# Pattern-row loads on ScalarE's queue, GpSimd's two products swapped, earlier transposes: a three-layer interaction kernel on one core

## The chip, the cores and the metric

The kernel runs on 1 core of one Trainium2 chip. The metric is the device time of one execution in microseconds (us); the median of several runs is quoted. Engines are named as in the profile: PE (TensorE), DVE (VectorE), ACT (ScalarE), POOL (GpSimd) and SP (SyncE, which only issues DMAs here).

## The reference, cut to what matters

For each of 2048 samples, 32 embedding rows of 16 numbers are gathered from 32 tables. Three layers then each form all pairs of a field of the embedding and a field of the layer's input, for each of the 16 columns, and mix them with a weight tensor:

```python
x0 = e                                   # (2048, 32, 16), gathered by ids
xk = x0
for W in (W0, W1, W2):                   # (32, 32, 64), (32, 64, 64), (32, 64, 64)
    xk = relu(einsum('bmd,bhd,mhk->bkd', x0, xk, W))
    outs.append(sum(xk, axis=2))
h = concatenate([concatenate(outs, axis=1), dense_ctx], axis=1)
h = relu(h @ W_top1 + b_top1); h = relu(h @ W_top2 + b_top2); y = h @ W_top3
```

## The kernel before, in words

**Tiles and steps.** The batch is cut into 16 tiles of 128 samples; a tile makes two steps, so there are 32 steps s of 1024 columns (two chunks of 512). A tile starts as 32 indirect gathers on POOL (`gather`, L341) into `emb`. PE transposes it (`transpose`, L471) into the PSUM bank pair `tr`, ACT copies it to `x0t` (`take_x0t`, L606), SP stores it as rows in `rows_dram` (`store_rows`, L213 and L216), and from there SP loads the repeated rows that a step multiplies with: `rep_a` (L228), `rep_b` (L233), 2 MB each per step, and for layer 0 the **partner** rows, called pattern rows here (`load_partner`, L243, seven DMAs, 0.5 MB).

**A step.** A layer's product is an elementwise multiply of the layer's input, held in PSUM by ACT copies, with `rep_a`/`rep_b`, and 64-column matmuls that sum it with the weights. DVE makes most of the products (`product`, L403, two tiles of 512 columns for both chunks at a time, into four `slot` buffers in rotation); POOL makes the rest (`products`, L362): two tiles of layer 1 and four of layer 2. PE sums them into a bank of `acc` (L493).

The layers are staggered. PE and DVE take, in step s, layer 1 of step s, layer 0 of step s + 1, then layer 2 of step s - 1, in that order. DVE's order in a step is: four products of layer 1 with `x_ps`; every second step the sum of `relu01` (L413), every fourth step that of `relu2` (`sum2`, L420, in steps 5, 9, ..., 29); three of layer 1 with `s_ps`; the two products of layer 0 with `tr`, which holds the partner rows; six of layer 2. That is 15 products.

**ACT's order** in step s, written out by hand at L734 to L761: `keep_relu2(s - 2)` (L707, what `sum2` adds up), `show_partner(s + 1)` (L626, partner rows into `tr`), `square` (L636), `show_x(2, s - 1)` (L674), `keep_relu01(0, s)` (L691), `show_s(2, s - 1)` (L681), `keep_x(2, s)` (L653), `keep_s(2, s)` (L665), `keep_x(1, s + 1)`, `keep_s(1, s + 1)`, `show_x(1, s + 1)`, in an even step `take_x0t`, `keep_relu01(1, s)`, `show_s(1, s + 1)`. `show_x(1, s + 1)` opens DVE's next step.

**Where a tile is turned.** `TURN_IN_FIRST` (L37) puts a transpose ahead of a numbered slot of layer 1, `TURN_IN_SECOND` (L38) ahead of slot 4 of layer 2 in the even steps from 4 on. PE waits there for the gathers of the tile.

**POOL's loop** (L375): `products(1, s + 1)`, `products(2, s)`, then 16 gathers. It waits for `keep_s` of the layer in question.

**SP's loop** (L289): in odd steps `load_partner(s + 2)`, in even steps the z stores; then a wait for DVE's fourth product of layer 2, `load_b(s + 1)`; then in an even step `turned_rows` (store rows, load `rep_a`, load partner, store the second rows), in an odd step `load_a(s + 2)`.

After the last step a small network of three matrix products (L577 to L594) ends the kernel.

Of the kernel before, what the change touches and what calls it, by code (L numbers as in the profile page):

```python
# [7 lines left out]
ACT = mybir.ActivationFunctionType  # L8
AX = mybir.AxisListType

P = 128
B, M, D, H = 2048, 32, 16, 64
NLAYER = 3
TILES = B // P
STEPS = 2 * TILES
CH = 512
DC = CH // P
COLS = 2 * CH
QUAD = 32
FB = 8  # L20
WIN = 8
ROWS = P + FB
ROWS_DMAS = 5
DRAM_STEPS = 4
A_TILES = 4
# [8 lines left out]
         1: (("x", 0, 2), ("x", 2, 2), ("x", 4, 2), ("x", 6, 2), ("s", 2, 2), ("s", 4, 2), ("s", 6, 2)),  # L34
         2: (("x", 0, 2), ("x", 2, 2), ("x", 4, 2), ("x", 6, 2), ("s", 0, 2), ("s", 2, 2))}
X_SLOTS = 4
TURN_IN_FIRST = {1: (1, 2), 3: (2, 2)}  # L37
TURN_IN_SECOND = {s: (s // 2 + 1, 4) for s in range(4, STEPS - 2, 2)}  # L38
IDS = 4
F1, F2 = 512, 256  # L40
NB = B // CH
# [27 lines left out]
PARTNER_BLOCKS = tuple((g, lo, hi, shift) for g in range(P // QUAD)  # L69
                       for lo, hi, shift in ((0, g, 0), (g, P // QUAD, 1)) if lo < hi)  # L70
PICKS = ROWS + P
SECOND_TILE_LEAD = 22


def partner_row(p):
# [5 lines left out]
def cin(nc, dense_t, ids, tables, w_top1, b_top1, w_top2, b_top2, w_top3, w0_pair, w0_swap,  # L81
        w0_own, w1, w2, rows_dram, z_dram, out):
    ctx = ExitStack()
    with ctx:
        def sb(name, shape, dt=F32):
            return ctx.enter_context(nc.sbuf_tensor(name, shape, dt))
# [9 lines left out]
        emb = [sb(f"emb{q}", [P, M, D]) for q in range(2)]  # L96
        x0t = sb("x0t", [H, 2, M // FB, P])
        partner = sb("partner", [P, 2, CH])
        squares = sb("squares", [M, 2, CH])
        rep_a = [sb(f"rep_a{n}", [P, A_TILES, COLS]) for n in range(NA)]  # L100
        rep_b = [sb(f"rep_b{n}", [P, B_TILES, COLS]) for n in range(NB_)]
        slots = [sb(f"slot{n}", [P, 2, SLOT_TILES, CH]) for n in range(NSLOT)]
# [31 lines left out]
        partner_total = [16 * len(PARTNER_BLOCKS) * max(0, s - 1) for s in range(STEPS)]  # L134
        fields = [of[0:M, :, :] for of in (x_sb[2], s_sb[2])]
        picks = relu01[0:M, :, :].rearrange("p b d -> p (b d)")[:, 0:PICKS]
        tile_banks = [x_ps, tr]
        mlp_banks = [bank[:, c, :] for bank in (tr, x_ps, s_ps) for c in range(2)]

        ids_in = [sem(f"ids_in{n}") for n in range(IDS)]  # L140
# [53 lines left out]
        def _(sp):  # L194
# [38 lines left out]
                    sp.dma_start(rep_b[s % NB_][:, t:t + n, :], windows(s, A_TILES + t, n))\  # L233
                        .then_inc(rep_b_in[s % NB_][g], 16)

            def load_partner(s):

                sp.wait_ge(rows_stored[s % 2], 16 * ROWS_DMAS * (s // 2 + 1))
                if s > 2:
                    sp.wait_ge(partner_shown, s)  # L240
                    sp.wait_ge(squared, s)
                for g, lo, hi, shift in PARTNER_BLOCKS:
                    sp.dma_start(partner[QUAD * g + FB * lo:QUAD * g + FB * hi, :, :]  # L243
                                 .rearrange("p c n -> p (c n)"), partner_rows(s, lo, hi, shift))\
                        .then_inc(partner_in, 16)

            def turned_rows(i):

                store_rows(2 * i)
                sp.wait_ge(rows_stored[0], 16 * ROWS_DMAS * (i + 1))  # L250
                for g in range(len(GROUPS)):
                    load_a(2 * i, g)
                load_partner(2 * i)
                store_rows(2 * i + 1)

            def store_z01(i):
# [32 lines left out]
            for s in range(1, STEPS - 1):  # L289
                if s in TURN_IN_FIRST:  # L290
                    turned_rows(TURN_IN_FIRST[s][0])
                if s % 2 == 1 and s + 2 < STEPS:
                    load_partner(s + 2)
                if s % 2 == 0:
                    store_z01(s // 2 - 1)
                if s % 4 == 1 and s >= 5:
                    store_z2((s - 5) // 4)
                sp.wait_ge(slot_full, x_slots_end(2, s - 1))
                sp.wait_ge(pool_full[2], s)
                load_b(s + 1)  # L300
                if s in TURN_IN_SECOND:
                    turned_rows(TURN_IN_SECOND[s][0])
                elif s % 2 == 1 and s + 2 < STEPS:
                    for g in range(len(GROUPS)):
                        load_a(s + 2, g)
                if s % 2 == 0 and s // 2 - 1 + IDS < TILES:
                    load_ids(s // 2 - 1 + IDS)
# [23 lines left out]
        @block.gpsimd  # L331
        def _(pool):
            def gather(i, ms):

                pool.wait_ge(ids_in[i % IDS], 16 * (i // IDS + 1))
                if i >= 2:
                    pool.wait_ge(transposed, i - 1)
                if i == 2:
                    pool.wait_ge(fields_turned, 2)
                for m in ms:  # L340
                    nc.gpsimd.indirect_dma_start(  # L341
                        emb[i % 2][:, m, :], None, tables[m][:, :],
                        bass.IndirectOffsetOnAxis(ap=ids_sb[:, i % IDS, m:m + 1], axis=0),
                    ).then_inc(gathered[i % 2], 16)

            def gather_half(n):

                if n < 2 * TILES:
                    gather(n // 2, range(M // 2 * (n % 2), M // 2 * (n % 2 + 1)))

            def products(layer, s):

                t, n = POOL_TILES[layer]
                if layer == 1:
                    pool.wait_ge(rep_a_in[s % NA][0], 16 * (s // NA + 1))
                else:
                    for g in range(len(GROUPS)):
                        pool.wait_ge(rep_b_in[s % NB_][g], 16 * (s // NB_ + 1))
                pool.wait_ge(s_kept[layer], s + 1)
                if s > 0:  # L360
                    pool.wait_ge(pool_used[layer], s)
                nc.gpsimd.tensor_tensor(  # L362
                    pool_prod[layer][:, :, :, :],
                    s_sb[layer][:, :, :].unsqueeze(2).broadcast_to([P, 2, n, CH]),
                    rep_tiles(s, t, n), ALU.mult).then_inc(pool_full[layer], 1)

            nc.gpsimd.memset(ident[:, :], 0.0).then_inc(ident_made, 1)
            pool.wait_ge(ident_made, 1)
            nc.gpsimd.affine_select(out=ident[:, :], in_=ident[:, :], compare_op=ALU.not_equal, fill=1.0,
                                    base=0, pattern=[[-1, P]], channel_multiplier=1).then_inc(ident_made, 1)  # L370
            gather(0, range(M))
            gather(1, range(SECOND_TILE_LEAD))
            products(1, 0)
            gather(1, range(SECOND_TILE_LEAD, M))
            for s in range(STEPS):  # L375
                if s + 1 < STEPS:
                    products(1, s + 1)
                products(2, s)
                gather_half(s + 4)

        @block.vector
# [80 lines left out]
        def _(pe):  # L462
# [17 lines left out]
                                               of[:, 2 * k + half:M * D:D], ident[:, :])  # L480
                last.then_inc(fields_turned, 1)

            def pick(half, at, bank):

                for c in range(2):
                    last = nc.tensor.matmul(bank[:, c, :], picks[:, at:at + P], fields[half][:, c, :],
                                            start=True, stop=True)
                return last

# [18 lines left out]
            def layer_of(layer, s, turn=(None, None), after=0):  # L508
# [3 lines left out]
                first = True  # L512
                if layer == 0:
                    pe.wait_ge(squared, s + 1)
                    pair_tile(bank, w0_own_sb[:, :], squares, True, False)
                    first = False
                for k, (of, t, width) in enumerate(SLOTS[layer]):
                    if k == turn[1]:
# [21 lines left out]
            transpose(0, 0)  # L540
            pe.wait_ge(picks_made, 2 + M // FB * (P // QUAD) + sum(hi - lo for _, lo, hi, shift in PARTNER_BLOCKS if shift))
            pe.wait_ge(fields_kept, 2)
            pick(0, ROWS, s_ps).then_inc(partner_shown, 1)
            pick(0, 0, tile_banks[0]).then_inc(tile_shown, 1)
            pe.wait_ge(x0t_ready, 1)
            pick(0, 1, tile_banks[1]).then_inc(tile_shown, 1)
            turn_fields(1, acc)
            for t in range(2, A_TILES):
                pe.wait_ge(rep_a_in[0][0], 8 * (t - 1))
                pick(0, t, tile_banks[t % 2]).then_inc(tile_shown, 1)  # L550
            pe.wait_ge(fields_kept, 4)
            pe.wait_ge(rep_a_in[0][1], 16)
            pick(1, ROWS, tr).then_inc(partner_shown, 1)
            pe.wait_ge(w0_summed, 1)
            layer_of(0, 0)
            layer_of(0, 1)
# [42 lines left out]
        def _(act):  # L599
# [15 lines left out]
            def keep_tile(t):  # L615

                act.wait_ge(tile_shown, t + 1)
                nc.scalar.activation(rep_a[0][:, t, :], tile_banks[t % 2][:, :, :].rearrange("p c n -> p (c n)"),  # L618
                                     ACT.Copy).then_inc(rep_a_in[0][t // 2], 8)

            def show_partner(s):

# [5 lines left out]
            def square(s):  # L628

                if s < 2:  # L630
                    act.wait_ge(partner_shown, s + 1)
                else:
                    act.wait_ge(partner_in, partner_total[s])
                if s >= 1:
                    act.wait_ge(slot_used, FIRST_SLOT[0, s - 1] + 1)
                nc.scalar.activation(squares[:, :, :], partner_ps[s][0:M, :, :] if s < 2 else partner[0:M, :, :],  # L636
                                     ACT.Square).then_inc(squared, 1)

            def keep_x(layer, s):
# [90 lines left out]
            keep_x(2, 0)  # L730
            take_x0t(1)
            keep_s(2, 0)
            keep_relu01(1, 0)
            for s in range(1, STEPS + 1):  # L734
                if s >= 2:
                    keep_relu2(s - 2)
                if s > 1 and s in TURN_IN_FIRST:
                    take_x0t(TURN_IN_FIRST[s][0])
                if s + 1 < STEPS:
                    show_partner(s + 1)  # L740
                    square(s + 1)
# [6 lines left out]
                    keep_s(2, s)  # L748
                if s + 1 < STEPS:
                    keep_x(1, s + 1)  # L750
                    keep_s(1, s + 1)
                    show_x(1, s + 1, (2, s - 1))
                if s in TURN_IN_SECOND:
                    take_x0t(TURN_IN_SECOND[s][0])
                if s < STEPS:
                    keep_relu01(1, s)
                if s + 1 < STEPS:
                    show_s(1, s + 1, (2, s - 1))
            keep_relu2(STEPS - 1)

            act.wait_ge(weights_in, 16 * 5)  # L761
# [57 lines left out]
```

## Time and profile before

| | |
|---|---|
| median of 3 runs | 1415.67 us (1411.62 to 1415.88) |
| the profiled execution, its own time | 1411.64 us |
| its span, first to last instruction | 1409.8 us |
| busy, share of the span | PE 86%, DVE 79%, POOL 65%, ACT 60% |
| DMA queues seen | one hardware queue (SP's), 171.52 MB; one software queue (POOL's gathers), 4.23 MB |

A line of a timeline gives the start in us, the duration, engine, line of the code, operation, output and input tile, how many instructions were merged, and in square brackets how long the engine sat idle before it and what it waited for. `issue` means that the profile shows no releaser. A duration of merged instructions is that of all of them.

### The profile page before, as it was taken

What the parts mean: (1) busy time and instruction counts of PE and PEld (TensorE: products, weight loads), DVE (VectorE), ACT (ScalarE), POOL (GpSimd) and SP (SyncE); (2) the same over time, 40 slices, a digit from 0 to 9 for tenths busy, and PEclk for the clock granted to TensorE, in tenths of its full rate; (3) what the DMA queues carried; (4) which work ended last, traced back from release to release, by engine and by line L of the source; (5) the groups of instructions that cost most, each with busy time, mean ns of one, the idle gap of its engine ahead of it and who ended that gap; (6) DMA issues with size and microseconds to landing.
All of it is one profiled execution on the core that took longest, in us unless ns stands there. A gap on an engine that the chain in (4) does not pass through costs nothing. (4 is left out here: it accounts for less than half of the span.)

```text
span 1409.8 us, 14000 instructions
## 1 busy us (share of the span) xinstructions
PE 1208.0 (86%) x5048; PEld 384.3 (27%) x5048; DVE 1115.7 (79%) x533; ACT 843.5 (60%) x883; POOL 915.4 (65%) x582
## 2 busy tenths in 40 slices
PE   0796969988988989988898989988897988889998
PEld 0222222322222222322222222322222222222343
DVE  0185969989797979989798979989797979989820
ACT  0266737576665747576675747676574748676432
POOL 7756885858586786858587685858587685724300
PEclk9798989999998999999999999999998999999999
DMA  2504353442524353442534353442435353442100
GB/s 45 193 28 139 112 172 136 159 150 84 187 102 131 124 171 138 153 156 81 169 105 149 124 170 138 143 167 73 157 104 167 126 169 140 131 175 93 43 6 1
DMA packets 85554, 176.65 MB, mean 125 GB/s; under 512 B 17800, under 2 KB 64648, under 8 KB 69340
## 3 DMA queue, kind: packets, MB, share of 16 engines
q1 hardware_dynamic: 69100, 171.52, 33.3%
q0 software_dynamic: 16384, 4.23, 4.0%
q8 instruction: 40, 0.66, 0.2%
q14 instruction: 30, 0.25, 0.0%
HBM read 156.28 MB, written 19.41 MB: 125 GB/s over the span
## 5 line engine op out<-in xcount | busy, mean ns | idle before, releaser
L493 PE MATMUL acc<-slot,w_sb 128*64 128x512 f32 x3840 | 909.3, 622 | 31.2 <-DVE slot L403 30.5
L341 POOL DMA_INDIRECT emb<-in_tbl,ids_sb x512 | 484.4, 946 | 152.3 <-issue 147.5
L493 PEld LDWEIGHTS acc<-slot,w_sb 128*64 128x64 f32 x3840 | 272.6, 143 | 656.5 <-issue 473.6
L403 DVE TENSOR_TENSOR slot<-x_ps,rep_b 128x2048 f32<-128x2048 f32 x128 | 286.9, 2283 | 32.6 <-PE acc L493 32.6
L362 POOL TENSOR_TENSOR pool_prod<-s_sb,rep_a 128x2048 f32<-128x2048 f32 x32 | 145.7, 4554 | 246.1 <-issue 179.2
L403 DVE TENSOR_TENSOR slot<-x_ps,rep_a 128x2048 f32<-128x2048 f32 x128 | 287.0, 2285 | 19.7 <-ACT x_ps L674 18.4
L362 POOL TENSOR_TENSOR pool_prod<-s_sb,rep_b 128x4096 f32<-128x4096 f32 x32 | 286.1, 8940 | 16.5 <-ACT s_sb L665 16.5
L665 ACT ACTIVATE s_sb<-x_sb 32x1024 f32<-32x1024 f32 x256 | 270.0, 1055 | 4.2
L403 DVE TENSOR_TENSOR slot<-s_ps,rep_a 128x2048 f32<-128x2048 f32 x98 | 221.1, 2284 | 62.6 <-ACT rep_a L618 56.4
L403 DVE TENSOR_TENSOR slot<-tr,rep_a 128x2048 f32<-128x2048 f32 x62 | 139.0, 2285 | 113.6 <-issue 78.2
L493 PE MATMUL acc<-pool_prod,w_sb 128*64 128x512 f32 x768 | 177.4, 597 | 2.3 <-POOL pool_prod L362 2.3
L653 ACT ACTIVATE x_sb<-acc 64x512 f32<-64x512 f32 x256 | 151.3, 591 | 20.8 <-PE acc L493 17.4
L626 ACT ACTIVATE tr<-partner 128x1024 f32<-128x1024 f32 x30 | 32.1, 1069 | 202.4 <-DMA partner<-rows_dram 202.4
L403 DVE TENSOR_TENSOR slot<-s_ps,rep_b 128x2048 f32<-128x2048 f32 x64 | 143.3, 2282 | 0.0
L691 ACT ACTIVATE relu<-x_sb 64x1024 f32<-64x1024 f32 x64 | 126.9, 1983 | 18.3 <-DVE z L413 17.5
L681 ACT ACTIVATE s_ps<-s_sb 128x1024 f32<-128x1024 f32 x64 | 69.1, 1080 | 73.2 <-DVE slot L403 73.1
L493 PE MATMUL acc<-squares,w_own_sb 32*64 32x512 f32 x128 | 43.1, 753 | 73.9 <-ACT squares L636 73.9
L707 ACT ACTIVATE relu<-acc 64x512 f32<-64x512 f32 x64 | 68.2, 1066 | 36.8 <-PE acc L493 36.2
L493 PEld LDWEIGHTS acc<-pool_prod,w_sb 128*64 128x64 f32 x768 | 55.4, 138 | 113.7 <-issue 111.8
L674 ACT ACTIVATE x_ps<-x_sb 128x1024 f32<-128x1024 f32 x64 | 65.5, 1023 | 30.7 <-DVE slot L403 29.9
L606 ACT ACTIVATE x0t<-tr 64x1024 f32<-64x1024 f32 x16 | 16.3, 1018 | 73.8 <-PE tr L471 73.8
L471 PE MATMUL tr<-ident,emb 128*64 128x128 f32 x128 | 22.6, 334 | 43.7 <-DMA emb<-in_tbl,ids_sb 43.7
(60 smaller groups left out, 259.7 us busy)
## 6 DMA issues: line engine op xcount, KB each, us to landing
rep_b<-rows_dram SPq DMA_DIRECT2D x64, 1024.0 KB, 6.7
rep_a<-rows_dram SPq DMA_DIRECT2D x62, 1024.0 KB, 7.8
rows_dram<-x0t SPq DMA_DIRECT2D x128, 128.0 KB, 2.4
emb<-in_tbl,ids_sb POOLq DMA_INDIRECT x512
partner<-rows_dram SPq DMA_DIRECT2D x60, 96.0 KB
partner<-rows_dram SPq DMA_DIRECT2D x30, 128.0 KB
partner<-rows_dram SPq DMA_DIRECT2D x60, 64.0 KB
partner<-rows_dram SPq DMA_DIRECT2D x60, 32.0 KB
```

What stands on the lines that cost most here:

```text
L341: nc.gpsimd.indirect_dma_start(emb[i % 2][:, m, :], None, tables[m][:, :], bass.IndirectOffsetOnAxis(ap=ids_sb[:, i % IDS, m:m + 1], axis= ...
L362: nc.gpsimd.tensor_tensor(pool_prod[layer][:, :, :, :], s_sb[layer][:, :, :].unsqueeze(2).broadcast_to([P, 2, n, CH]), rep_tiles(s, t, n), ...
L403: nc.vector.tensor_tensor(slots[n % NSLOT][:, :, 0:width, :], x[:, :, :].unsqueeze(2).broadcast_to([P, 2, width, CH]), rep_tiles(s, t, wid ...
L471: last = nc.tensor.transpose(tr[0:H, half, P * j:P * (j + 1)], of[:, P * j + half:P * (j + 1):2], ident[:, :])
L493: last = nc.tensor.matmul(bank[H * c:H * c + H, :], weight, moving[:, c, :], start=start, stop=stop)
L626: nc.scalar.activation(partner_ps[s][:, :, :], partner[:, :, :], ACT.Copy).then_inc(partner_shown, 1)
L653: last = nc.scalar.activation(x_sb[layer][H * half:H * half + H, c, :], bank[H * c:H * c + H, :], ACT.Relu)
L665: last = nc.scalar.activation(s_sb[layer][QUAD * quad:QUAD * (quad + 1), :, :], x_sb[layer][of:of + QUAD, :, :], ACT.Copy)
L674: nc.scalar.activation(x_ps[:, :, :], x_sb[layer][:, :, :], ACT.Copy).then_inc(x_ready[layer], 1)
L681: nc.scalar.activation(s_ps[:, :, :], s_sb[layer][:, :, :], ACT.Copy).then_inc(s_ready[layer], 1)
L691: nc.scalar.activation(relu01[H * layer:H * layer + H, :, d:d + 2 * DC].rearrange("k b d -> k d b"), x_sb[layer + 1][0:H, :, :].rearrange( ...
L707: last = nc.scalar.activation(relu2[H * half:H * half + H, :, d:d + DC].rearrange("k b d -> k d b"), bank[H * c:H * c + H, :].rearrange("k ...
```

## The change

Layer 2's POOL product goes ahead of layer 1's from step 3 on. A tile is transposed ahead of slot 3 of layer 2 (slot 5 in step 2) and, for tile 1, ahead of slot 0 of layer 1; tile 2 moves from step 3 to step 2. ACT takes `x0t` right after `keep_x(1, s + 1)`, and in those steps `show_x` goes ahead of `keep_s`. The partner loads leave SP's queue; ACT issues them at the end of its step. In the start, the shown tiles get banks of their own, are copied in halves, and step 1's squares a buffer of their own; 28 of tile 1's gathers come ahead of POOL's first product, not 22.

```diff
-TURN_IN_FIRST = {1: (1, 2), 3: (2, 2)}
-TURN_IN_SECOND = {s: (s // 2 + 1, 4) for s in range(4, STEPS - 2, 2)}
+TURN_IN_FIRST = {1: (1, 0)}
+TURN_IN_SECOND = {s: (s // 2 + 1, 5 if s == 2 else 3) for s in range(2, STEPS - 2, 2)}
...
-SECOND_TILE_LEAD = 22
+SECOND_TILE_LEAD = 28
...
-        tile_banks = [x_ps, tr]
+        tile_banks = [[x_ps[:, c, :] for c in range(2)], [tr[:, c, :] for c in range(2)],
+                      [x_ps[:, c, :] for c in range(2)], [bank[:, :] for bank in acc]]
+        squares1 = relu2[0:M, :, :].rearrange("p b d -> p (b d)")[:, COLS:2 * COLS]\
+            .rearrange("p (c n) -> p c n", c=2)
+        squares_of = [squares1 if s == 1 else squares for s in range(STEPS)]
...
             def turned_rows(i):
...
-                load_partner(2 * i)
                 store_rows(2 * i + 1)
...
-                if s % 2 == 1 and s + 2 < STEPS:
-                    load_partner(s + 2)
...
                 elif s % 2 == 1 and s + 2 < STEPS:
+                    sp.wait_ge(rows_stored[1], 16 * ROWS_DMAS * ((s + 2) // 2 + 1))
                     for g in range(len(GROUPS)):
                         load_a(s + 2, g)
...
             for s in range(STEPS):
-                if s + 1 < STEPS:
+                if s < 3:
                     products(1, s + 1)
                 products(2, s)
+                if s >= 3 and s + 1 < STEPS:
+                    products(1, s + 1)
                 gather_half(s + 4)
...
-            for t in range(2, A_TILES):
-                pe.wait_ge(rep_a_in[0][0], 8 * (t - 1))
-                pick(0, t, tile_banks[t % 2]).then_inc(tile_shown, 1)
+            pe.wait_ge(rep_a_in[0][0], 8)
+            pick(0, 2, tile_banks[2]).then_inc(tile_shown, 1)
             pe.wait_ge(fields_kept, 4)
+            pick(0, 3, tile_banks[3]).then_inc(tile_shown, 1)
+            pe.wait_ge(rep_a_in[0][0], 16)
+            pick(1, ROWS, [tr[:, c, :] for c in range(2)]).then_inc(partner_shown, 1)
             pe.wait_ge(rep_a_in[0][1], 16)
-            pick(1, ROWS, tr).then_inc(partner_shown, 1)
...
+            def load_partner(s):
+
+                act.wait_ge(rows_stored[s % 2], 16 * ROWS_DMAS * (s // 2 + 1))
+                if s > 2:
+                    act.wait_ge(partner_shown, s)
+                    act.wait_ge(squared, s)
+                for g, lo, hi, shift in PARTNER_BLOCKS:
+                    act.dma_start(partner[QUAD * g + FB * lo:QUAD * g + FB * hi, :, :]
+                                  .rearrange("p c n -> p (c n)"), partner_rows(s, lo, hi, shift))\
+                        .then_inc(partner_in, 16)
...
+            load_partner(2)
             keep_relu01(1, 0)
...
-                if s > 1 and s in TURN_IN_FIRST:
-                    take_x0t(TURN_IN_FIRST[s][0])
...
                     keep_x(1, s + 1)
-                    keep_s(1, s + 1)
-                    show_x(1, s + 1, (2, s - 1))
-                if s in TURN_IN_SECOND:
+                    if s in TURN_IN_SECOND and s > 2:
+                        take_x0t(TURN_IN_SECOND[s][0])
+                        show_x(1, s + 1, (2, s - 1))
+                        keep_s(1, s + 1)
+                    else:
+                        keep_s(1, s + 1)
+                        show_x(1, s + 1, (2, s - 1))
+                if s == 2:
                     take_x0t(TURN_IN_SECOND[s][0])
                 if s < STEPS:
                     keep_relu01(1, s)
                 if s + 1 < STEPS:
                     show_s(1, s + 1, (2, s - 1))
+                if s + 2 < STEPS:
+                    load_partner(s + 2)
```

## Rows read from the trace of the kernel before

**Rows 1.** Who waited for whom, whole span: us in total, times, longest.

```profile
ACT tr L626 <- DMA partner<-rows_dram: 202.4, 15, 18.9
```

**Rows 2.** Busy time per engine in twelve periods of two steps.

```profile
287.00:366.40 79.40, 70.97 (x304) 21.89 (x304) 68.50 (x31) 51.21 (x54) 57.35 (x37) 0.94 0.42 139
...
sum 956.01, PE 847.66 PEld 263.38 DVE 834.70 ACT 614.29 POOL 675.71; mean PE 70.64 PEld 21.95 DVE 69.56 ACT 51.19 POOL 56.31
```

**Rows 3.** Timeline of DVE: first two waits for partner rows, then one period.

```profile
125.04 4.49 DVE L403 TENSOR_TENSOR slot<-tr,rep_a 128x2048 f32<-128x2048 f32 x2 [14.04 <-ACT tr L626]
...
208.00 4.49 DVE L403 TENSOR_TENSOR slot<-tr,rep_a 128x2048 f32<-128x2048 f32 x2 [13.14 <-ACT tr L626]
...
685.35 4.49 DVE L403 TENSOR_TENSOR slot<-tr,rep_a 128x2048 f32<-128x2048 f32 x2 [7.32 <-issue]
...
704.53 4.49 DVE L403 TENSOR_TENSOR slot<-x_ps,rep_a 128x2048 f32<-128x2048 f32 x2 [0.53 <-ACT x_ps L674]
...
722.11 4.48 DVE L403 TENSOR_TENSOR slot<-tr,rep_a 128x2048 f32<-128x2048 f32 x2
...
739.69 4.48 DVE L403 TENSOR_TENSOR slot<-x_ps,rep_a 128x2048 f32<-128x2048 f32 x2
745.24 4.49 DVE L403 TENSOR_TENSOR slot<-x_ps,rep_b 128x2048 f32<-128x2048 f32 x2 [1.06 <-PE acc L493]
749.64 2.27 DVE L420 TENSOR_REDUCE z<-relu 128x128 f32<-128x2048 f32 x1
...
764.38 4.49 DVE L403 TENSOR_TENSOR slot<-tr,rep_a 128x2048 f32<-128x2048 f32 x2 [5.87 <-issue]
```

**Rows 4.** Timeline of ACT over the same period.

```profile
684.24 1.03 ACT L626 ACTIVATE tr<-partner 128x1024 f32<-128x1024 f32 x1 [13.41 <-DMA partner<-rows_dram]
685.20 1.04 ACT L636 ACTIVATE squares<-partner 32x1024 f32<-32x1024 f32 x1
...
703.40 1.03 ACT L674 ACTIVATE x_ps<-x_sb 128x1024 f32<-128x1024 f32 x1
...
733.38 4.25 ACT L665 ACTIVATE s_sb<-x_sb 32x1024 f32<-32x1024 f32 x4
...
743.36 1.02 ACT L606 ACTIVATE x0t<-tr 64x1024 f32<-64x1024 f32 x1 [4.67 <-PE tr L471]
744.40 2.01 ACT L691 ACTIVATE relu<-x_sb 64x1024 f32<-64x1024 f32 x1
...
747.26 2.12 ACT L707 ACTIVATE relu<-acc 64x512 f32<-64x512 f32 x2
763.27 1.03 ACT L626 ACTIVATE tr<-partner 128x1024 f32<-128x1024 f32 x1 [13.88 <-DMA partner<-rows_dram]
```

**Rows 5.** Timeline of SP's DMA issues over the same period.

```profile
678.49 2.29 SPq L216 DMA_DIRECT2D rows_dram<-x0t  x1
...
735.41 0.80 SPq L233 DMA_DIRECT2D rep_b<-rows_dram  x2
744.46 2.63 SPq L213 DMA_DIRECT2D rows_dram<-x0t  x4
...
749.07 0.80 SPq L228 DMA_DIRECT2D rep_a<-rows_dram  x2
749.98 4.69 SPq L243 DMA_DIRECT2D partner<-rows_dram  x7
```

**Rows 6.** Timeline of PE around a tile's transposes.

```profile
732.04 7.04 PE L493 MATMUL acc<-slot,w_sb 128*64 128x512 f32 x32
742.23 1.09 PE L471 MATMUL tr<-ident,emb 128*64 128x128 f32 x8 [3.15 <-DMA emb<-in_tbl,ids_sb]
```

**Rows 7.** Timeline of POOL: the tile's last gather, then the two products.

```profile
735.88 0.94 POOL L341 DMA_INDIRECT emb<-in_tbl,ids_sb  x1 [0.30 <-issue]
737.77 4.53 POOL L362 TENSOR_TENSOR pool_prod<-s_sb,rep_a 128x2048 f32<-128x2048 f32 x1 [0.95 <-issue]
742.25 8.98 POOL L362 TENSOR_TENSOR pool_prod<-s_sb,rep_b 128x4096 f32<-128x4096 f32 x1
```

More of the change, by code:

```diff
@@ L98, in cin @@
         partner = sb("partner", [P, 2, CH])
-        squares = sb("squares", [M, 2, CH])
+        squares = sb("squares", [M, 2, CH])[:, :, :]
         rep_a = [sb(f"rep_a{n}", [P, A_TILES, COLS]) for n in range(NA)]
@@ L234, in load_b @@
                         .then_inc(rep_b_in[s % NB_][g], 16)
[L236 to L245, printed above, removed]
             def turned_rows(i):
@@ L481, in turn_fields, with pick @@
                 last.then_inc(fields_turned, 1)
-            def pick(half, at, bank):
+            def pick(half, at, banks):
                 for c in range(2):
-                    last = nc.tensor.matmul(bank[:, c, :], picks[:, at:at + P], fields[half][:, c, :],
+                    last = nc.tensor.matmul(banks[c], picks[:, at:at + P], fields[half][:, c, :],
                                             start=True, stop=True)
@@ L514, in layer_of @@
                     pe.wait_ge(squared, s + 1)
-                    pair_tile(bank, w0_own_sb[:, :], squares, True, False)
+                    pair_tile(bank, w0_own_sb[:, :], squares_of[s], True, False)
                     first = False
@@ L542, in _ @@
             pe.wait_ge(fields_kept, 2)
-            pick(0, ROWS, s_ps).then_inc(partner_shown, 1)
+            pick(0, ROWS, [s_ps[:, c, :] for c in range(2)]).then_inc(partner_shown, 1)
             pick(0, 0, tile_banks[0]).then_inc(tile_shown, 1)
@@ L617, in keep_tile @@
                 act.wait_ge(tile_shown, t + 1)
-                nc.scalar.activation(rep_a[0][:, t, :], tile_banks[t % 2][:, :, :].rearrange("p c n -> p (c n)"),
-                                     ACT.Copy).then_inc(rep_a_in[0][t // 2], 8)
+                for c in range(2):
+                    nc.scalar.activation(rep_a[0][:, t, CH * c:CH * (c + 1)], tile_banks[t][c],
+                                         ACT.Copy).then_inc(rep_a_in[0][t // 2], 4)
+            def load_partner(s):
[7 more added lines that the diff above has]
+                        .then_inc(partner_in, 16)
             def show_partner(s):
@@ L633, in square @@
                     act.wait_ge(partner_in, partner_total[s])
-                if s >= 1:
+                if s >= 2:
                     act.wait_ge(slot_used, FIRST_SLOT[0, s - 1] + 1)
-                nc.scalar.activation(squares[:, :, :], partner_ps[s][0:M, :, :] if s < 2 else partner[0:M, :, :],
+                if s == 1:
+                    act.wait_ge(w0_summed, 1)
+                nc.scalar.activation(squares_of[s], partner_ps[s][0:M, :, :] if s < 2 else partner[0:M, :, :],
                                      ACT.Square).then_inc(squared, 1)
```

## The prediction, made before the changed kernel was run

> **What bounds the kernel now.** I read the busy times by period first, then who waited for whom, then DVE's timeline, and ACT, SP, PE and POOL around DVE's gaps. From the layer 0 product of one odd step to the next is a period of two steps; twelve of them, from 287.0, take 956.0 us, 79.67 each. DVE is busy for 69.56 of that, PE for 70.64 (part of it at the low clock after waits), POOL 56.3, ACT 51.2 [rows 2]. So DVE is the floor, and 10.1 us a period are lost around it. The even step, 704.53 to 739.69, has no gap: 35.16 us for 15 products and one sum, 2.2 each [rows 3]. The odd step has all the loss: 7.32 and 5.87 before the layer 0 product; 1.06 before the third product (waiting for PE); 0.53 before the next step (waiting for ACT) [rows 3].
>
> The large gap is the partner rows: ACT waits for their DMA 15 times, 202.4 us in all, 13.4 and 13.9 in this stretch [rows 1, 4]. The reader should follow one of them back. The tile's last gather issues at 735.88 [rows 7]; PE transposes at 742.23 after 3.15 idle [rows 6]; ACT copies `x0t` at 743.36 [rows 4]; SP stores from 744.46, issues `rep_a` (2 MB) at 749.07, and the seven partner loads behind it, 749.98 to 754.67 [rows 5]; they are in only at 763.27 [rows 4], 8.6 us after the last issue, 14.2 after `rep_a`'s. From there ACT has a chain of its own, 684.24 to 704.43, 20.2 us from `show_partner` to the end of the next step's `show_x` [rows 4], while DVE needs 17.6 from layer 0 to the next step (722.11 to 739.69) [rows 3].
>
> **The change, part by part.** Marks are us after the end of an even step (739.69 in the rows).
>
> *POOL's swap.* `keep_s(2)` is over before `keep_s(1)` starts at 733.38, so the 8.98 product can start 4 us sooner than POOL started anything (737.77), and the 4.53 one follows it [rows 4, 7]. In a loop of 8.98 + 4.53 + 16 gathers of 1.25 (0.94 and 0.30) = 33.5 us [rows 7] the last gather then comes some 5 us sooner, ahead of `load_b` (735.41), not beside it. Cost: layer 1's product comes later; PE wants it after four products of DVE, and I have it done at 9.6, when those four are. Cover enough, nothing charged.
>
> *Transposes at slot 3.* PE has its third layer 2 slot of four done at 732.04 + 5.28 = 737.3, mark -2.4 [rows 6]. If the gathers are in, transposes (1.09) end at -1.3, `x0t` (1.02) at -0.3, `show_x` (1.03, now behind it) at 0.8. DVE's step thus starts 0.8 late, but the 1.06 for PE goes, and the rows start 743.36 + 1.02 - 739.39 = 5.0 us sooner [rows 3, 4]. `keep_s` ends at 5.1 [rows 4]; POOL's 4.53 follows.
>
> *Partner loads on ACT.* SP's `x0t` to `rep_a` takes 4.6 us (744.46 to 749.07) [rows 5]; from -0.2, and beside `load_b`, I take rows stored at mark 6. The change adds a wait for that on ACT; behind it in ACT's order stand `keep_relu2`, then `show_partner`, the squares, and all of the next step. ACT hands over work ahead of ends (685.20 starts before 684.24 + 1.03) [rows 4], so I let the issues overlap the two copies before them. Before, ACT issued no DMA; the nearest row is the same seven on SP, 4.69 [rows 5]: below, 0 (hidden whole); above, the slowest single issue, 2.29 each or 16. I take 4.7: 6 to 10.7. Over a period ACT gets 51.2 + 9.4 = 60.6, which fits. SP loses those 9.4; its `load_b` is held by DVE, so that is worth nothing by itself. In an odd step the loads start from rows long stored and are wanted over 10 us later; ACT has idled there before, so nothing is charged.
>
> *What is late next.* `keep_relu2` feeds `sum2`, which DVE runs after four products of every second odd step. Before, it ended at 749.38, just under DVE's 749.64 [rows 3, 4]. Now 10.7 + 2.12 = 12.9, and DVE is there at 0.8 + 8.8 = 9.6: **a new wait of 3.3**. Layer 0 then comes at 12.9 + 2.2 + 6.6 = 21.7, the next step at 39.3. With 35.16 for the even step, this period is 74.5.
>
> In an odd step without that sum DVE reaches layer 0 at 0.8 + 7 x 2.2 = 16.2, and could end at 33.8. ACT can't end before partner landing + 20.2. Landing: 2.5 MB took 14.2 us after `rep_a`'s issue [rows 4, 5]; with an equal share for both queues the 0.5 MB are in after two fifths of it, 5.7, at mark 12; if they end together, at 20.2. I take 15, a little under the middle, since the issues run to 10.7. The step ends at 35.2, the period is 70.4.
>
> A rule of the Trainium skill speaks against this gain. By "DMA: Bandwidth & Descriptors", section "Issuing engines are not separate DMA queues", DMAs from all engines share the same 16 DMA engines and interleave, and issuing from another one saves only issue time; its section on queues lets each engine go round between queues, which is the equal share. No row of before has two hardware queues, so it stays a rival below (queue sharing buys nothing).
>
> *The start.* The first wait (14.04 at 125.04): transposes two slots sooner, 4.4, and up to 8.6 from the queue, of which I take 5.3. The second (13.14 at 208.00): tile 2 moves a step forward, which can take all of it; I take 10.5 [rows 3]. Own banks, halved copies, step 1's own squares and 28 early gathers: from -1 (28 against 22 gathers could hold POOL's first product) to +2; I take 1. Together 21.2.
>
> *The sum.* Start 21.2; the period 208.0 to 287.0 (with `sum2`) 79.0 - 74.5 = 4.5; twelve periods, half with `sum2`, 72.4 on average: 12 x 7.2 = 87. The tail is untouched. In all 113 off the profiled execution's 1411.64 (span 1409.8 and 1.84 around it), 1299. That execution is 4 under the median of the runs shown, 1415.67, so I say 1301.
>
> **The rivals.**
>
> 1. *No new wait at `sum2`*: the ACT issues are cheap or hidden, over by mark 7.5. Odd steps end at 36.0 with the sum and near 34.5 without; periods of 71.2 and 69.7, mean 70.4: 12 x 9.2 + 7.8 + 21 = 139, **1273**. For it: ACT hands work over early. Against: the same seven take 4.7 on SP.
>
> 2. *Queue sharing buys nothing*: partner and `rep_a` land together at 20.2, every odd step ends at 40.4, periods of 75.6: 12 x 4.1 + 3.4 + 10.6 (start without the queue's part) = 63, **1349**. For it: both move the same bytes at once.
>
> 3. *The transposes don't come sooner*: gathers still hold PE to 742.23 (they did by 3.15) [rows 6]. Then the step moves less than said, and `show_x`, now behind `x0t`, starts DVE at 5.7, not 0.8. Periods of 77.3: 12 x 2.4 + 21 = 50, **1362**. Against: by POOL's order the gathers should be in by then.
>
> 4. *Slower than before*: an issue on ACT costs as much as SP's slowest, 2.29 [rows 5]. Each load holds ACT 11.3 longer; in 15 odd steps it goes straight into `sum2` or into ACT's 20.2 us chain: 1301 + 170 = **1471**. It decides against the change from 113 / (15 x 7) = 1.07 us above SP's 0.67, so 1.74 each. Against: that row is one issue behind a full queue; ACT's would hold seven.
>
> **How the numbers follow.** Forecast 0.50, rival 1 0.20, rival 2 0.15, rival 3 0.10, rival 4 0.05. A measurement of this kernel can tell about 0.3%, 4 us, from no change. All but rival 4 are faster by far more: faster 0.94, slower 0.05, and 0.01 for a chance sum in between. The range takes in the forecast with rivals 1 and 2, 1268 to 1352; rivals 3 and 4 are left out.
>
> **What would show it.** The waits of ACT for partner DMAs fall from 202 us to under 60; PE's transposes start before the even step's end with no wait for gathers; DVE waits about 3 us for `keep_relu2` (L707's work) before L420 in steps 5, 9 and so on, seven times; the other odd steps lose under 2 us before layer 0; a period is 70 to 75; two hardware queues appear, and ACT's issues take about 0.65 each. It is wrong if `rep_a` is late (layer 0 needs it too), if `sum2` does not wait, or if the even steps get gaps.

## The result and the profile after

The changed kernel takes 1373.04 us (median of 4, 1372.21 to 1376.3) against 1415.78 (median of 4) for the kernel before on the same chip: ratio 0.9708, 95% interval 0.9684 to 0.9733, so 2.9% faster. The profiled execution took 1376.3 with a span of 1374.5, 35.3 less than the span of before. The prediction, 1301, had the direction right and 113 us of gain where the medians show 43; the time lies above its range (1268 to 1352).

From the waits of the changed kernel, whole span (us in total, times, longest), beside [rows 1]:

```profile
ACT tr L632 <- DMA partner<-rows_dram: 248.0, 30, 9.8
...
DVE z L413 <- ACT relu L715: 21.1, 8, 4.1
```

The wait that was to fall under 60 us has grown from 202.4 to 248.0. It now comes in every step, not in every second one. The second line is the new wait at `sum2` that the prediction named; one of its eight, 4.1, was there before, so the new part is 17.0 in seven waits, 2.4 each.

Twelve periods of two steps, layer 0 product to layer 0 product, beside [rows 2] (busy us of PE, PEld, DVE, ACT, POOL with counts, the granted clock, the DMA share, GB/s):

```profile
281.65:1207.66 926.01, 835.51 (x3644) 253.62 (x3642) 835.08 (x378) 611.85 (x637) 678.11 (x423) 0.96 0.43 142
```

A period takes 926.01 / 12 = 77.17 us, against 79.67 before and 72.4 in the prediction. DVE's busy time is the same as before (835.08 against 834.70), so the 30 us came out of its gaps, and 7.6 us a period are still lost around it.

DVE's timeline, beside [rows 3]: two layer 0 products in the start, then one period and the next odd step.

```profile
125.16 4.49 DVE L396 TENSOR_TENSOR slot<-tr,rep_a 128x2048 f32<-128x2048 f32 x2 [12.04 <-ACT tr L632]
...
205.44 4.49 DVE L396 TENSOR_TENSOR slot<-tr,rep_a 128x2048 f32<-128x2048 f32 x2 [10.46 <-ACT tr L632]
...
646.15 4.49 DVE L396 TENSOR_TENSOR slot<-x_ps,rep_a 128x2048 f32<-128x2048 f32 x2 [0.82 <-ACT x_ps L682]
...
667.86 4.49 DVE L396 TENSOR_TENSOR slot<-tr,rep_a 128x2048 f32<-128x2048 f32 x2 [6.23 <-issue]
...
687.04 4.49 DVE L396 TENSOR_TENSOR slot<-x_ps,rep_a 128x2048 f32<-128x2048 f32 x2 [0.92 <-ACT x_ps L682]
...
723.10 4.49 DVE L396 TENSOR_TENSOR slot<-x_ps,rep_a 128x2048 f32<-128x2048 f32 x2 [0.81 <-ACT x_ps L682]
...
734.24 2.29 DVE L413 TENSOR_REDUCE z<-relu 128x128 f32<-128x2048 f32 x1 [2.25 <-ACT relu L715]
...
744.80 4.49 DVE L396 TENSOR_TENSOR slot<-tr,rep_a 128x2048 f32<-128x2048 f32 x2 [1.69 <-PE acc L486]
```

The even step, 687.04 to 722.29 (723.10 less its gap), takes 35.25 and has no gap, as before. The odd step starts 0.8 late, as forecast, but still stands 6.23 us before layer 0. The step with `sum2` waits 2.25 there and 1.69 before layer 0.

ACT's timeline, beside [rows 4]; the even step ends at 645.33 (646.15 less 0.82), and marks count from there. The `ACTq` lines are its DMA issues.

```profile
643.97 1.02 ACT L600 ACTIVATE x0t<-tr 64x1024 f32<-64x1024 f32 x1 [5.07 <-PE tr L464]
...
650.35 2.00 ACT L699 ACTIVATE relu<-x_sb 64x1024 f32<-64x1024 f32 x1
650.98 1.21 ACTq L623 DMA_DIRECT2D partner<-rows_dram  x2
652.16 1.09 ACT L689 ACTIVATE s_ps<-s_sb 128x1024 f32<-128x1024 f32 x1
652.21 3.26 ACTq L623 DMA_DIRECT2D partner<-rows_dram  x5
655.52 2.12 ACT L715 ACTIVATE relu<-acc 64x512 f32<-64x512 f32 x2 [2.27 <-PE acc L486]
666.74 1.03 ACT L632 ACTIVATE tr<-partner 128x1024 f32<-128x1024 f32 x1 [9.10 <-DMA partner<-rows_dram]
...
685.90 1.03 ACT L682 ACTIVATE x_ps<-x_sb 128x1024 f32<-128x1024 f32 x1
...
743.68 1.03 ACT L632 ACTIVATE tr<-partner 128x1024 f32<-128x1024 f32 x1 [9.48 <-DMA partner<-rows_dram]
```

SP's DMA issues, beside [rows 5], in the start and in the same odd step:

```profile
108.08 0.80 SPq L232 DMA_DIRECT2D rep_a<-rows_dram  x2
...
645.08 3.27 SPq L217 DMA_DIRECT2D rows_dram<-x0t  x4
...
650.97 0.80 SPq L232 DMA_DIRECT2D rep_a<-rows_dram  x2
652.00 2.68 SPq L217 DMA_DIRECT2D rows_dram<-x0t  x4
```

PE's transposes, beside [rows 6], hardly wait for gathers any more. Two lines of the waits over the whole span, first of the kernel before, then of the changed one, and the transposes of this step:

```profile
PE tr L471 <- DMA emb<-in_tbl,ids_sb: 43.7, 14, 3.7
PE tr L464 <- DMA emb<-in_tbl,ids_sb: 1.2, 1, 1.2
...
637.59 5.32 PE L486 MATMUL acc<-slot,w_sb 128*64 128x512 f32 x24
642.85 1.09 PE L464 MATMUL tr<-ident,emb 128*64 128x128 f32 x8
```

So `x0t` ends at mark -0.3, the rows are stored at 5.6 (650.97), and ACT's seven issues take 4.5 us beside its two copies. All that is as forecast. Then the rows land only at mark 21.4 (666.74): 15.8 us after the rows were stored, where the kernel before took 14.2 from the same point [rows 4, 5]. From the landing ACT's chain takes 20.2 us to the end of `show_x` (686.93), exactly as before. The landing sets the step. It takes 1.6 us longer from that point, against 3.7 us by which `rep_a` is issued sooner (mark 9.4 to 5.6), so it comes only 2.2 sooner than before (mark 23.6 to 21.4).

What the DMA engines did meanwhile, by windows of two microseconds (columns as above; the last two are DMA share and GB/s):

```profile
653.00:655.00 2.00, 1.83 (x8) 0.37 (x8) 2.00 (x2) 0.25 (x1) 2.00 (x1) 1.00 1.04 410
...
659.00:661.00 2.00, 2.00 (x12) 0.72 (x10) 2.00 (x2) 0.00 (x0) 1.70 (x2) 1.00 0.94 276
661.00:663.00 2.00, 2.00 (x12) 0.71 (x10) 0.63 (x1) 0.00 (x0) 1.39 (x3) 1.00 0.29 95
663.00:665.00 2.00, 0.89 (x6) 0.01 (x2) 0.00 (x0) 0.00 (x0) 1.58 (x2) 1.00 0.27 69
665.00:667.00 2.00, 0.00 (x0) 0.00 (x0) 0.00 (x0) 0.26 (x1) 1.51 (x2) 1.00 0.23 54
```

From 653 to 661 they are 0.83 to 1.04 busy, and then for six microseconds about a quarter, 0.23 to 0.29, at 54 to 95 GB/s, while ACT, and from 661.6 DVE, stand and wait. That tail is what neither the forecast nor its rivals had.

The profile also tells the queues apart: q1 is SP's, q10 ACT's (packets, MB, share of the 16 engines). The first two lines are 651 to 661, the third is 661 to 666.7:

```profile
q1 hardware_dynamic: 1315, 2.55, 73.1%
q10 hardware_dynamic: 79, 0.25, 7.0%
...
q10 hardware_dynamic: 79, 0.27, 11.7%
```

So the two queues did not get equal shares. While SP's queue moved 2.55 MB, ACT's moved half of its 0.52; the other half came after that, on 11.7% of the engines.

### The profile page after: what moved, and what is told of

It reads as the page before. It is cut to its first block and busy times, and to the rows that moved or that the text cites. A ratio compares the mean times of both kernels' runs of the same rounds, so it can differ in the third digit from the quotient of the medians.

```text
span 1374.5 us, 14017 instructions
## 1 busy us (share of the span) xinstructions
PE 1199.9 (87%) x5048; PEld 376.1 (27%) x5048; DVE 1116.0 (81%) x533; ACT 840.8 (61%) x887; POOL 917.0 (67%) x582
## 5 line engine op out<-in xcount | busy, mean ns | idle before, releaser
L486 PEld LDWEIGHTS acc<-slot,w_sb 128*64 128x64 f32 x3840 | 265.4, 140 | 689.5 <-issue 444.1
L632 ACT ACTIVATE tr<-partner 128x1024 f32<-128x1024 f32 x30 | 30.8, 1028 | 248.0 <-DMA partner<-rows_dram 248.0
L682 ACT ACTIVATE x_ps<-x_sb 128x1024 f32<-128x1024 f32 x64 | 65.1, 1017 | 4.8 <-DVE slot L396 4.0
```

The source lines that it names most:

```text
L486: last = nc.tensor.matmul(bank[H * c:H * c + H, :], weight, moving[:, c, :], start=start, stop=stop)
L632: nc.scalar.activation(partner_ps[s][:, :, :], partner[:, :, :], ACT.Copy).then_inc(partner_shown, 1)
L682: nc.scalar.activation(x_ps[:, :, :], x_sb[layer][:, :, :], ACT.Copy).then_inc(x_ready[layer], 1)
```

## The experiments

Three theories stand after this. T1: the seven loads sit on few of the 16 DMA engines, so they finish late by themselves. T2: all loads and stores share one throughput, and the partner rows are simply behind too many bytes. T3, the forecast's: what counts is the queue in which they stand, and the time is lost elsewhere.

**The loads back on SP, the rest of the change kept.**

```diff
 def turned_rows(i):
     ...
         load_a(2 * i, g)
+    load_partner(2 * i)
...
+                if s % 2 == 1 and s + 2 < STEPS:
+                    load_partner(s + 2)
...
-                    act.dma_start(partner[...
+                    sp.dma_start(partner[...
```

> The changed kernel with one part undone: the partner loads are SP's again, at the places they had before. Theories 1 and 2: the rows land 14 us after rep_a's issue, at or a little ahead of where the changed kernel has them (15.7), ACT is free of the issues so DVE does not wait at sum2; time 1355 to 1378, not slower than the changed kernel's 1373. Theory 3: the queue's part of the gain is lost, time over 1385.

1346.1 us, ratio to before 0.9528 (0.9503 to 0.9553): **27 us faster than the whole change**. Its SP issues and ACT's partner copy:

```profile
633.42 0.80 SPq L232 DMA_DIRECT2D rep_a<-rows_dram  x2
634.33 4.68 SPq L247 DMA_DIRECT2D partner<-rows_dram  x7
```

```profile
647.48 1.03 ACT L635 ACTIVATE tr<-partner 128x1024 f32<-128x1024 f32 x1 [9.39 <-DMA partner<-rows_dram]
```

From `rep_a`'s issue to the landing it is 14.1 us, as in the kernel before, and 1.7 less than with the issues on ACT. Over all 15 odd steps the means are 14.15 and 16.0; 15 times 1.9 is 28, about the 27. The time is below the 1355 to 1378 that T1 and T2 expected. The part of the change that was to pay most costs.

**The kernel before, with only the loads moved to ACT.**

```diff
-                load_partner(2 * i)
...
-                if s % 2 == 1 and s + 2 < STEPS:
-                    load_partner(s + 2)
...
                     show_s(1, s + 1, (2, s - 1))
+                if s + 2 < STEPS and s != 2:
+                    load_partner(s + 2)
```

> The kernel before with one thing changed: the partner loads are issued by ACT at the end of its step (for tile 2 right after its x0t) instead of by SP. Theory 1 (the seven partner loads put their bytes on a few of the 16 DMA engines, where rep_a's share lies too, so the queue does not matter): ACT waits for the partner rows nearly as long as before, 170 to 230 us in all, the rows land 14 to 16 us after rep_a's issue, and the time is 1400 to 1430. Theory 2 (all bytes share one throughput, whatever engine they lie on): the same as theory 1 here. Theory 3, my forecast's (standing behind rep_a in SP's queue was the wait): landing 8 to 10 us after the rows are stored, time 1300 to 1350.

1444.12 us against 1413.94, ratio 1.0216 (1.0183 to 1.0249): 30 us slower, past what any theory expected. From its waits, and one landing (`rep_a` and the first partner load both issue at 688.12):

```profile
ACT tr L624 <- DMA partner<-rows_dram: 266.4, 30, 21.0
...
DVE z L407 <- ACT relu L705: 38.2, 8, 5.7
```

```profile
688.12 4.61 ACTq L615 DMA_DIRECT2D partner<-rows_dram  x7
692.78 2.14 ACT L705 ACTIVATE relu<-acc 64x512 f32<-64x512 f32 x2 [6.42 <-issue]
704.12 1.03 ACT L624 ACTIVATE tr<-partner 128x1024 f32<-128x1024 f32 x1 [9.20 <-DMA partner<-rows_dram]
```

The landing takes 16.0 us here, 1.8 more than on SP (14.2 and 16.0 are also the means of the 15 odd steps); here `relu` idles 6.42 as well, 1.8 of it until the rows are stored and 4.6 behind the issues. T3 falls by both runs: taking the loads out of SP's queue does not pay.

**The change without POOL's swap.**

```diff
-                if s < 3:
+                if s + 1 < STEPS:
                     products(1, s + 1)
                 products(2, s)
-                if s >= 3 and s + 1 < STEPS:
-                    products(1, s + 1)
```

> The changed kernel with POOL's two products in the order of before. If the swap is what brings the gathers in ahead of the earlier transposes: PE waits for gathers at the transposes again, 4 to 7 us in most even steps, show_x behind x0t starts DVE's odd step 4 to 7 us late, and the time is 1410 to 1460, the whole gain gone. If the transposes' place alone does it: 1365 to 1380.

1433.43 us, ratio to before 1.0137 (1.0118 to 1.0157). PE waits for the gathers at the new, earlier place, and DVE for the `show_x` behind it:

```profile
672.04 1.92 PE L462 MATMUL tr<-ident,emb 128*64 128x128 f32 x8 [4.77 <-DMA emb<-in_tbl,ids_sb]
```

```profile
676.18 4.49 DVE L394 TENSOR_TENSOR slot<-x_ps,rep_a 128x2048 f32<-128x2048 f32 x2 [6.48 <-ACT x_ps L680]
```

This is rival 3's mechanism (DVE starts 5.7 late, it said; 6.5 here). PE waits 65.5 us in all for gathers at its transposes, in 14 waits, as against 1.2 with the swap. The swap is worth 60 us of the change (1433.43 to 1373.04); without it the change would be 1.4% slower than before. What the earlier transposes alone would do is not shown, since this run keeps the loads on ACT, which cost 27 to 30 us.

**The partner rows alone.** SP issues `rep_a` and the second rows only when the partner rows are in.

```diff
                 sp.wait_ge(rows_stored[0], 16 * ROWS_DMAS * (i + 1))
+                sp.wait_ge(partner_in, partner_total[2 * i])
```

> The changed kernel, but in the even steps SP issues rep_a and the second rows only when the partner rows are in, so that the partner loads have the DMA engines nearly to themselves. Theory 1: from the rows stored to the partner in ACT's reach 9 to 11 us, the issues being over after 4.7; DMA engines busy about two to four tenths meanwhile. Theory 2: 0.5 MB alone is in 2 to 3 us behind the last issue, 7 us in all. The time is 1380 to 1430 since rep_a now comes late.

One run: 1347.61 us. The first issue is at 639.56 and the copy at 649.06, 9.5 us with `rep_a` and the second rows held back. The windows of that stretch:

```profile
640.00:642.00 2.00, 1.78 (x10) 0.48 (x8) 2.00 (x2) 2.00 (x2) 2.00 (x1) 1.00 0.11 25
642.00:644.00 2.00, 1.74 (x10) 0.31 (x6) 2.00 (x2) 0.15 (x1) 1.90 (x1) 1.00 0.22 82
644.00:646.00 2.00, 2.00 (x10) 0.74 (x12) 2.00 (x1) 1.88 (x2) 1.64 (x2) 1.00 0.25 89
646.00:648.90 2.90, 2.90 (x16) 1.00 (x14) 2.90 (x3) 0.22 (x1) 2.17 (x3) 1.00 0.19 54
649.10:656.00 6.90, 4.68 (x22) 1.20 (x18) 3.53 (x2) 6.85 (x8) 5.38 (x6) 0.95 0.89 287
```

Half a megabyte takes 9.5 us at a share of 0.11 to 0.25; the 2 MB of `rep_a` behind it run at 0.89 and 287 GB/s. ACT's queue alone, from 639 to 649:

```profile
q10 hardware_dynamic: 158, 0.52, 14.4%
```

A share of 14.4% is 2.3 of the 16 engines, and 0.52 MB in 10 us is 52 GB/s, 23 for each busy engine; `rep_a`'s window comes to 20 (287 GB/s over 0.89 of 16). So the strided rows do not move slowly where they move: few engines are at work on them at a time. T1 holds for the tail. Over the 15 odd steps the rows took 9.4 to 10.8 us. The time was expected to get worse, since `rep_a` comes late, and got 25 us better: the partner rows were worth more than I gave them, even though DVE now waits 65.1 us in all for `rep_a`.

The Trainium skill has a rule for this: by "DMA: Bandwidth & Descriptors", section "Why a DMA increments its semaphore by 16 and not by 1", a DMA is spread over the largest number of engines up to 16 that divides the slowest dimension above 1 of both its access patterns. The seven loads read blocks of 4, 1, 3, 2, 2, 3 and 1 groups of 8 rows, a stride apart; by that rule they would use 4, 8, 3, 2, 2, 3 and 8 engines, an estimate. The mean of 2.3 busy engines agrees; no row names the single engines.

**Sixteen loads of eight partitions.** The same strided rows and bytes, still on ACT, one group a load.

```diff
+LOAD_BLOCKS = tuple((g, i, i + 1, shift) for g, lo, hi, shift in PARTNER_BLOCKS for i in range(lo, hi))
...
-                for g, lo, hi, shift in PARTNER_BLOCKS:
+                for g, lo, hi, shift in LOAD_BLOCKS:
```

> The changed kernel with the partner rows loaded by 16 DMAs of 8 partitions each in place of seven of 8 to 32; the same strided rows, the same bytes, the same queue. Theory 1: each such load lies on 8 engines, 64 KB on the fullest in place of 168 KB, so the rows land 2 to 4 us behind the last issue, where the changed kernel has 11 between them; 16 issues take about 10 us, so the landing itself is 12 to 15 after the rows are stored. Theory 2: landing 15.8 or later after the rows are stored as before. Either way the longer issue makes DVE wait at sum2, 5 to 9 us instead of 2.3, and the time is 1365 to 1410.

One run: 1343.05 us, better than expected. The sixteen issues cost 0.40 us each, 6.4 in all, and the rows land 12.3 us after they are stored (634.83 to 647.17), not 15.8. The longer issue raises the waits at `sum2` from 21.1 to 34.3 us in all, and the run is 30 us faster all the same.

**The rows stored in order.** In each step the 32 rows are stored twice more, in order and turned by one within each eight, with three more DMAs, so that each load reads consecutive rows; loads on ACT.

```diff
-ROWS_DMAS = 5
+ROWS_DMAS = 8
+PITCH = ROWS + 2 * M
...
-                           ap=[[QUAD * COLS, hi - lo], [COLS, FB], [1, COLS]])
+                           ap=[[COLS, FB * (hi - lo)], [1, COLS]])
...
+                for row, lo, hi in ((0, 0, H), (M + 1, 0, H - FB), (M, H - FB, H)):
+                    sp.dma_start(...rows_dram..., x0t[lo:hi, s % 2, :, :])
```

> The changed kernel, with the 32 rows stored twice more per step, once in order and once turned by one within each eight (three more stores, 0.25 MB), so that each of the seven partner loads reads 8, 16, 24 or 32 consecutive rows; same bytes, same issue, same destinations. Theory 1: a load of consecutive rows is spread over 8 to 16 engines where the strided one had 2 to 4, the rows land 2 to 4 us behind the last issue, 7 to 9 after the rows are stored; the odd steps without sum2 lose under 2 us before layer 0, the period is 70 to 73, the time 1290 to 1335. Theory 2: more bytes, so the landing is as late or later, 15 to 18 us after the rows are stored, time 1373 to 1395.

1340.84 us (0.9483 of before, 0.9458 to 0.9507). Issues 0.45 us each; landing 12.2 after the rows are stored (636.02 to 648.26), where 7 to 9 were expected; the time lies between T1's 1290 to 1335 and T2's 1373 to 1395. The three stores have a price: from the first store to the rows stored it is 7.2 us (628.83 to 636.02), 5.9 in the change. The windows before the landing:

```profile
642.00:644.00 2.00, 2.00 (x12) 0.62 (x10) 2.00 (x2) 0.00 (x0) 1.39 (x3) 1.00 1.00 279
644.00:646.00 2.00, 2.00 (x12) 0.71 (x10) 1.38 (x1) 0.00 (x0) 1.70 (x2) 1.00 1.01 206
646.00:648.00 2.00, 1.64 (x8) 0.29 (x4) 0.00 (x0) 0.00 (x0) 1.39 (x3) 1.00 1.04 306
```

The tail at a quarter is gone, all engines are busy to the end, and the rows still wait: now for `rep_a` and the stores that share the engines. T1 is the tail, T2 is the rest; the next three runs test that.

**Place and pattern apart.** Three runs have the loads on SP: in order and ahead of `rep_a`; as they are and ahead of it; in order and behind it. The edits are those of the runs before, and for the place

```diff
                 sp.wait_ge(rows_stored[0], 16 * ROWS_DMAS * (i + 1))
+                load_partner(2 * i)
                 for g in range(len(GROUPS)):
                     load_a(2 * i, g)
-                load_partner(2 * i)
```

> The rows in order of e5_rows_in_order, with the partner loads on SP and issued ahead of rep_a. By theory 1 plus what e5 showed (all engines busy to the end, 12 us, since partner, rep_a and the second rows then share them): the partner lands 5 to 8 us after the rows are stored, rep_a 9 to 12; no wait of DVE before layer 0, no wait at sum2, periods of 70 to 72, time 1285 to 1320. If the order on one queue gives no precedence, landing stays at 12 and the time at 1325 to 1345.

> The changed kernel with its seven partner loads, as they are (rows a stride apart), on SP and issued ahead of rep_a; rows stored and all else as in the change. It parts the two edits that were made together in the run with rows in order and loads first (1278.66 us). If the place in the queue is what counts, the time is that run's: 1275 to 1285, partner in under 8 us after the rows are stored. If the pattern of the loads counts as well (they took 9.5 us alone, at a quarter of the DMA engines), the partner rows land 9.5 to 11 after the first issue, 3 to 4 later than with rows in order, at the end of what DVE can cover: 1285 to 1320. If the pattern is all, the time stays near the loads behind rep_a, 1335 to 1350.

> The changed kernel with rows stored in order as well and the seven partner loads on SP behind rep_a, where the kernel before had them. Other half of the same two edits. If the place counts most, the rows queue behind 2 MB of rep_a and land 11 to 14 us after its issue: 1320 to 1350, little better than the strided loads in the same place (1346.1). If the pattern is all, they land with rep_a's end and the time comes near 1279 to 1295.

| loads | us (ratio to before, 95%) | landing after rows stored: one step (mean of 15 odd steps) |
|---|---|---|
| ACT, strided (the change) | 1373.04 (0.9708, 0.9684 to 0.9733) | 15.8 (16.0) |
| SP behind `rep_a`, strided | 1346.1 (0.9528, 0.9503 to 0.9553) | 14.1 (14.15) |
| ACT, in order | 1340.84 (0.9483, 0.9458 to 0.9507) | 12.2 (12.3) |
| SP ahead of `rep_a`, strided | 1322.95 (0.9355, 0.9337 to 0.9373) | 11.6 (12.4) |
| SP behind `rep_a`, in order | 1317.6 (0.9310, 0.9294 to 0.9327) | 10.5 (10.65) |
| SP ahead of `rep_a`, in order | **1278.66** (0.9040, 0.9019 to 0.9061) | 6.7 (5.4) |

From the loads on SP behind `rep_a`, as they were, the place alone gives 23 us, the pattern alone 28.5, both 67. So neither is all: the loads in order behind `rep_a`, 1317.6, lie between the 1320 to 1350 expected if the place counts most and the 1279 to 1295 if the pattern is all. The last version is faster than the 1285 to 1320 expected of it, and beats both kernels. Its own lines, first SP's, then ACT's:

```profile
678.00 3.19 SPq L253 DMA_DIRECT2D partner<-rows_dram  x7
681.24 0.82 SPq L238 DMA_DIRECT2D rep_a<-rows_dram  x2
```

```profile
684.71 1.03 ACT L641 ACTIVATE tr<-partner 128x1024 f32<-128x1024 f32 x1 [3.80 <-DMA partner<-rows_dram]
```

This landing, 6.7, is the longest of its 15; the others took 4.7 to 5.9. DVE's layer 0 follows at 689.74 without a gap, and ACT waits 43.3 us in all for partner rows. With the loads first but strided, `rep_a` is issued and served later and DVE waits for it, 56.8 us in all:

```profile
638.60 4.62 DVE L410 TENSOR_TENSOR slot<-tr,rep_a 128x2048 f32<-128x2048 f32 x2 [3.47 <-DMA rep_a<-rows_dram]
```

That this run was slower than forecast (1285 to 1320) comes from there as well as from a landing of 11.6 (12.4 on average), above the 9.5 to 11 expected.

## Why the prediction was wrong in size

*POOL's swap and the transposes at slot 3: right.* PE's waits for gathers at its transposes fall from 43.7 us to 1.2, `x0t` ends at -0.3, `show_x` starts DVE 0.8 late. Without the swap rival 3's mechanism comes true, but not its price: 1362 said, 1433 measured, with the loads' landing in it. With the loads left on SP these parts, with those of the start, give 68 us (1413.94 to 1346.1).

*The ACT issues: right in price.* 4.5 us against 4.7 forecast, beside the copies; even in the start the seven take no more than 5.3, far from rival 4's 2.29 each. Why that one store of SP took 2.29 no run shows; that the queue was full is an assumption. *The wait at `sum2`: right in kind.* 2.4 on average, 3.3 forecast; but there the landing ends last anyway.

*The odd step's own loads: right.* ACT waits for them now, which the forecast left out, but DVE has no gap at the layer 0 product that follows.

*The landing: the step that failed*, "I take 15". It is 21.4, past even the 20.2 at which both would end together. With ACT's 20.2 behind it, an odd step without the sum ends at 41.7 (687.04 less 645.33) and not at 35.2, one with it at 41.8 (764.10, DVE's next step, less 722.29) and not at 39.3. The mean of 6.5 and 2.5 is 4.5 a period; twelve give 54 of the 57 us that the twelve periods are above the forecast (926 against 12 x 72.4 = 869). I had split 2.5 MB by bytes and equal shares. The shares were not equal: by 661 SP's queue had moved 2.55 MB and ACT's 0.25. And the shape of the loads was not in it: the seven need 9.5 us even alone, as few engines work on them at a time. On ACT they land 1.8 us later than behind `rep_a` on SP. The rule of the Trainium skill that the forecast weighed, that issuing elsewhere saves only issue time, was nearer than the equal share. Rival 2 (1349) was the nearest in mechanism. Rival 3's 1362 is nearer to 1373 by luck, since its condition did not come. Rival 2's own sum has a slip: it takes the queue's 5.3 off the start twice, where the forecast names it once; with 15.9 in place of 10.6 it gives 1343.

*The start: the same step, and the worth of the earlier transposes.* For the first wait I took 4.4 for transposes and 5.3 for the queue. `rep_a` is issued at 108.08, only 1.85 sooner than in the kernel before; the rows land 16.0 later instead of 14.0, and layer 0 starts at 125.16 against 125.04. For the second wait I took 10.5 from turning tile 2 a step sooner. The rows are stored at 188.58, 4.1 sooner (192.71 before), since the transposes only move from 185.79 to 181.78, and they land 15.7 later instead of 14.2; the wait ends 2.6 sooner (205.44). So 18.6 us of the 21.2 are missing there: some 9 from the landings (the 5.3 for the queue and 3.6 by which they got longer), some 9 from the transposes, 1 from the rest of the start.

The 35 us by which the spans differ fall short of 113 by 78: 18.6 in the start, 1.7 in the period after it, 57 in the twelve.

*Open:* why the loads land later from ACT than behind `rep_a` on SP. The mean difference is 1.9 us in the change, 1.8 in the kernel before and 1.6 with rows in order, so it does not hang on the pattern. With the loads on ACT, SP issues the second rows' stores (0.54 MB) beside them and not behind them; at the 287 GB/s of `rep_a`'s window 0.54 MB take 1.9 us, an estimate. That this is the cause is argued from the order of the issues and was not tried by itself.

## What to carry to other kernels

A small transfer that a step waits for is timed by itself first: its bytes over its time, and the DMA share meanwhile, show whether it is the queue or its own shape that makes it late. If the share is low in the last microseconds before it lands, change its pattern (consecutive rows, or more and smaller DMAs), and put it ahead of the large transfers in the same queue; moving it to another engine's queue did neither here and cost 27 to 30 us (23 with rows in order). When a step is moved ahead, move what feeds it as well: without POOL's swap the changed kernel lost 60 us.

## What the runs showed of the hardware

- Half a megabyte in seven strided loads took 9.5 us with the engines otherwise nearly free, at a DMA share of 0.11 to 0.25; 2 MB behind it ran at 287 GB/s. For each busy engine both moved about the same, 23 and 20 GB/s.
- Of two hardware queues at work together, SP's moved 2.55 MB in ten microseconds and ACT's, with the seven strided loads, 0.25 MB.
- The price of an issue on ACT differed with the pattern: 0.64 us for the seven strided loads, 0.45 with consecutive rows, 0.40 for the sixteen small ones, in the steps shown.
- ACT issues DMAs while its own ACTIVATE runs (650.98 inside the copy of 650.35 in the change), but the next ACTIVATE in its order waits for the last issue: in the kernel before with the loads moved, `relu` started 0.05 us after the seventh (692.73 to 692.78) and had idled 6.42, 4.6 of it during the issues.
